# A pre-norm linear-attention block with a gated feed-forward on one core: small steps and three gelu sums moved to VectorE, one input transfer moved to another queue, new orders on all engines

## The chip, the cores and the metric

The kernel runs on one core of a Trainium2 chip. The time is device microseconds of one execution. PE is TensorE, PEld its weight loads, DVE is VectorE, ACT is ScalarE, POOL is GpSimd and SP is SyncE, which only issues transfers here; a q behind a name is the queue that issues from that engine.

## The reference

x has the shape 4 x 1024 x 128 in fp32. All weights are 128 x 128, there are 16 heads of depth 8, and `_layernorm` has no gain.

```python
h = _layernorm(x)                                   # eps 1e-5
q = elu(h @ Wq + bq) + 1;  k = elu(h @ Wk + bk) + 1;  v = h @ Wv + bv
k = k / sqrt(sum(k * k, per head) + 1e-6)
attn = (q @ k^T) @ v                                # per head, no softmax
y = h + attn @ Wo + bo
x1 = x + layernorm(y, eps 1e-6) * gamma + beta
h3 = _layernorm(x1)
scores = h3 @ w_router                              # per batch, the 768 largest of 1024 tokens
out = x1 + where(token kept, gelu(h3 @ w_block), h3)
```

## The kernel before

The 4096 tokens are eight groups (u, or unit) of four tiles of 128 tokens; a batch (b) is two groups. The program is written by hand with one instruction list per engine; semaphores are the only link between the lists, and each list runs in order. So the order of each engine is just the order of the calls in the source, and an instruction that waits holds up all that stands behind it on its engine.

For each group the work is as follows. VectorE takes mean and squares of x (`bn_x`, L789), GpSimd makes the variance and its power -0.5 (`roots1`, L378 and L379), VectorE or ScalarE normalises (`normalise1`, L798 or L517), TensorE transposes the tiles (L1152) and multiplies by the key and query weights (L1183, L1175), ScalarE takes the exponentials, VectorE forms keys and queries (`k_half`, `q_half`), and key norms come from ScalarE and VectorE. The keys are multiplied by their norms (`scale_k`, 128x512): on GpSimd for groups 0 to 5 (L401), on VectorE for 6 and 7 (L832), as the letters of `KEYS_BY` say. For each batch TensorE multiplies tokens by keys (`attention_matrix`, L1192), then by the value and output weights, and gives y for each group (`y_half`, L1216 and L1217). The squares of y come from ScalarE or VectorE (`y_stats`, `Y_STATS`), their roots from GpSimd (`roots2`, L415 and L416), and VectorE multiplies by gamma and adds the residual (`residual`, L876). The residual stream waits in `xb_sb`, into which beta is added by transfers of GpSimd's queue (`add_beta`, L395).

x1 is normalised a third time: statistics on VectorE (L883), variance and power on GpSimd (`roots3`, L430 and L431), then three small GpSimd instructions (`affine3`, L439 to L441) that make gain and shift, with which ScalarE forms h3 + x1 (`norm_sum`, L621). TensorE multiplies by the block and router weights, ScalarE takes gelu (L614), and GpSimd adds x1 to it (`gelu_sum`, L446, 128x512).

The 256 least tokens of a batch are found by ranks. VectorE compares each score with all later ones (`compare`, L908: eight per batch, 128x1024 down to 128x128, fp32 in and bf16 out), masks the diagonal blocks (`mask_own`, L917), and TensorE sums the results; ScalarE copies one part of the sums (`copy_sums`, L635). VectorE turns the ranks into flags (`drop_first`, L921, and `drop_last`, L926, 128x4 each) and replaces dropped tokens (`merge`, L931). SyncE stores each group as soon as it is merged. The last batch goes in halves, last half first (`FINE`).

`BANK_USES` names, for each of the eight PSUM banks, its uses in order; a use waits until the one before it has been read (`take`).

Of the kernel before, what the change touches and what calls it, by code (L numbers as in the profile page):

```python
# [20 lines left out]
def preln_linear_attention_mod_ffn(nc, x, wq, bq, wk, bk, wv, bv, wo, bo, gamma, beta, w_router, w_block, out):  # L21
# [18 lines left out]
    ROOT_GROUPS = ((0,), (1,), (2, 3), (4, 5), (6, 7))  # L40
    FINE = (3,)
    OWN_BY = 'DDDD'
    KEYS_BY = 'PPPPPPDD'
    Y_STATS = 'ADADDDDA'
# [6 lines left out]
    with ExitStack() as ctx:  # L51
# [3 lines left out]
        def sem(name):  # L55
# [31 lines left out]
        minus_r1, shift1 = sb("minus_r1", [P, B * T]), sb("shift1", [P, B * T])  # L87
        minus_r3, shift3, gain3 = sb("minus_r3", [P, B * T]), sb("shift3", [P, B * T]), sb("gain3", [P, B * T])
# [60 lines left out]
        yg_done, x1_done, x1_stats_done = sem("yg_done"), sem("x1_done"), sem("x1_stats_done")  # L149
        r3_done, affine_done = sem("r3_done"), sem("affine_done")  # L150
# [7 lines left out]
        gelu_sums, merged = sem("gelu_sums"), sem("merged")  # L158
# [3 lines left out]
            (("hf", 1), ("q", 2), ("k", 6), ("y", 0), ("xt", 1), ("z", 1), ("xt", 3), ("z", 5), ("z", 12),  # L162
             ("s", 7), ("ra", 2),),
            (("hf", 0), ("k", 0), ("k", 2), ("q", 5), ("wz", 0), ("s", 1), ("xt", 4), ("z", 4), ("xt", 5),
             ("s", 2), ("sums", 1), ("s", 4), ("sums", 3), ("ra", 1),),
            (("k", 1), ("h", 5), ("M", 0), ("y", 1), ("xt", 0), ("z", 2), ("z", 7), ("xt", 7), ("sums", 2),
             ("z", 15), ("sums", 6),),
            (("wp", 0), ("k", 3), ("h", 6), ("k", 7), ("z", 0), ("M", 3), ("s", 3), ("rb", 0), ("z", 14),
             ("ra", 3),),
            (("h", 1), ("q", 1), ("k", 5), ("M", 2), ("y", 4), ("y", 6), ("z", 8), ("z", 11), ("z", 13),  # L170
             ("rb", 3),),
            (("q", 0), ("q", 3), ("h", 7), ("rp", 0), ("q", 7), ("s", 0), ("z", 6), ("ra", 0), ("rb", 1),
             ("rb", 2),),
            (("h", 3), ("q", 4), ("q", 6), ("y", 3), ("y", 5), ("y", 7), ("xt", 6), ("z", 10), ("s", 6),
             ("sums", 5), ("sums", 7),),
            (("h", 2), ("h", 4), ("k", 4), ("M", 1), ("y", 2), ("xt", 2), ("z", 3), ("sums", 0), ("z", 9),
             ("s", 5), ("sums", 4),),
        )
        place = {use: (n, at) for n, uses in enumerate(BANK_USES) for at, use in enumerate(uses)}
# [1293 lines left out]
```

## Time and profile before

| | us |
|---|---|
| median of 2 runs | 95.96 (95.45 to 96.46) |
| profiled execution | 96.03 |
| its span, first to last instruction | 94.3 |
| VectorE busy in the span | 83.0 (88%) |
| TensorE busy | 82.3 (87%) |
| GpSimd busy | 67.8 (72%) |
| ScalarE busy | 66.8 (71%) |

Busy time is the time in which an engine executes; register work, semaphores and the issue of transfers are not in it. A share near 90% of two engines says that both are close to being the bound, not which of them is it in which part. The granted TensorE clock is 0.978 of full speed on average.

### The profile page before, as it was taken

To read this page: it belongs to the slowest core of one execution; us is meant where nothing else is said; L and a number is where in the kernel's file an instruction comes from. 1 tells how busy PE (TensorE), PEld (TensorE's weight loads), DVE (VectorE), ACT (ScalarE), POOL (GpSimd) and SP (SyncE) were. 2 spreads that over 40 slices of the span, in tenths; PEclk is the share of its full clock that TensorE was granted. 3 is DMA by queue.
4 is the path that set the end of the run, shared out by engine and by line. 5 is a ranking of instruction groups with operands and counts; after the bars stand their busy time and mean duration, and the time that the engine had idled before them with its cause. 6 is when DMAs were issued, how large, how long until landed. Compare 5 with 4: busy or idle time off the path is not lost.

```text
span 94.3 us, 2399 instructions
## 1 busy us (share of the span) xinstructions
PE 82.3 (87%) x814; PEld 70.1 (74%) x816; DVE 83.0 (88%) x225; ACT 66.8 (71%) x178; POOL 67.8 (72%) x124
## 2 busy tenths in 40 slices
PE   4994968989999999999999999998979999896810
PEld 1352646864779998999999889997868988675700
DVE  4326999999989798999999999989997999999850
ACT  5003499999898994555999899978443999981900
POOL 5352789796979986788888898999988388760000
PEclk9999999999999999999999999999975999999998
DMA  0899979969990399900000000000000210300796
GB/s 28 246 309 285 219 229 302 288 108 140 142 133 7 37 140 139 126 10 0 0 0 7 0 0 0 0 0 3 7 0 0 66 56 8 103 7 0 201 280 186
DMA packets 18113, 8.99 MB, mean 95 GB/s; under 512 B 819, under 2 KB 18102, under 8 KB 18102
## 3 DMA queue, kind: packets, MB, share of 16 engines
q1 hardware_dynamic: 12704, 6.23, 24.4%
q0 software_dynamic: 4160, 2.10, 20.5%
q10 hardware_dynamic: 1238, 0.53, 2.0%
q8 instruction: 6, 0.10, 0.4%
q14 instruction: 5, 0.04, 0.1%
HBM read 4.66 MB, written 2.10 MB: 72 GB/s over the span
## 4 chain that ended last, share of the span: by engine, by line
DVE 27%; PE 27%; POOL 20%; ACT 7%; issue 6%; DMA 5%; ACTq 2%; DVEq 1%
DVE beats L908 8%; POOL r L416 6%; PE bank L1175 5%; POOL r L431 5%; DMA x_sb<-in_L_attn_x_dram 5%; DVE bn L789 5%; DVE norm_sb L798 5%; PE bank L1192 4%; PE bank L1217 3%; PE bank L1183 3%; PE bank L1216 3%; POOL x_sb L446 3%; PE bank L1299 2%; ACT x_sb L614 2%; PE bank L1244 2%
## 5 line engine op out<-in xcount | busy, mean ns | idle before, releaser
L908 DVE TENSOR_SCALAR beats<-s_row,s_col 128x1024 bf16<-128x1024 f32 (+7 forms) x32 | 18.7, 640 | 0.0
L446 POOL TENSOR_TENSOR x_sb<-x_sb,xb_sb 128x512 f32<-128x512 f32 x8 | 11.6, 1460 | 3.3 <-ACT x_sb L614 3.3
L621 ACT ACTIVATE norm_sb<-xb_sb,shift,gain 128x128 f32<-128x128 f32 x32 | 13.2, 498 | 0.2 <-POOL shift L441 0.2
L1216 PE MATMUL bank<-M_sb,qT 128*128 128x128 f32 x64 | 12.4, 276 | 0.0
L1217 PE MATMUL bank<-back,hT 128*128 128x128 f32 x64 | 12.4, 275 | 0.0
L614 ACT ACTIVATE x_sb<-bank,r 128x128 f32<-128x128 f32 x32 | 9.5, 377 | 1.0 <-DVE s_col L891 1.0
L1216 PEld LDWEIGHTS bank<-M_sb,qT 128*128 128x128 f32 x64 | 9.8, 192 | 0.5 <-ACT M_sb L584 0.4
L1235 PE MATMUL bank<-wz_c,hT 128*128 128x129 f32 x64 | 9.6, 291 | 0.3 <-ACT x_sb L614 0.3
L1217 PEld LDWEIGHTS bank<-back,hT 128*128 128x128 f32 x64 | 9.7, 192 | 0.0
L431 POOL TENSOR_TENSOR r<-var,minus_half 128x4 f32<-128x4 f32 x8 | 9.1, 1136 | 0.7
L416 POOL TENSOR_TENSOR r<-var,minus_half 128x4 f32<-128x4 f32 x8 | 8.2, 1024 | 0.7
L1235 PEld LDWEIGHTS bank<-wz_c,hT 128*128 128x128 f32 x64 | 8.3, 200 | 0.4 <-issue 0.4
L1183 PE MATMUL bank<-w_c,hT 128*128 128x128 f32 x56 | 7.4, 278 | 0.8 <-ACT hT L539 0.8
L876 DVE SCALAR_TENSOR_TENSOR xb_sb<-bank,r,xb_sb 128x128 f32<-128x128 f32 x28 | 7.8, 338 | 0.3 <-issue 0.3
L1183 PEld LDWEIGHTS bank<-w_c,hT 128*128 128x128 f32 x56 | 6.9, 192 | 1.5 <-ACT hT L539 1.3
L1192 PE MATMUL bank<-k_sb,norm_sb 128*128 128x128 f32 x64 | 7.8, 275 | 0.0
L1175 PE MATMUL bank<-hT,w_c 128*128 128x512 f32 x16 | 7.7, 593 | 0.0
L1192 PEld LDWEIGHTS bank<-k_sb,norm_sb 128*128 128x128 f32 x64 | 7.5, 192 | 0.0
L401 POOL TENSOR_TENSOR k_sb<-k_sb,k_rnorm 128x512 f32<-128x512 f32 x6 | 6.3, 1075 | 1.5 <-DVE k_rnorm L826 1.5
L1256 PE MATMUL bank<-ident,beats 128*128 128x128 bf16 x108 | 7.0, 221 | 0.3 <-issue 0.3
L628 ACT COPY s_row<-bank 128x512 f32<-128x512 f32 x8 | 4.6, 591 | 3.2 <-PE bank L1244 3.2
L789 DVE BATCH_NORM_STATS2 bn<-x_sb 128x6 f32<-128x256 f32 x14 | 5.0, 423 | 2.1 <-DMA x_sb<-in_L_attn_x_dram 2.1
(134 smaller groups left out, 225.3 us busy)
## 6 DMA issues: line engine op xcount, KB each, us to landing
xb_sb<-in_L_attn_x_dram SPq DMA_DIRECT2D x4, 512.0 KB, 7.1
xb_sb<-beta_sb POOLq DMA_DIRECT2D x4, 512.0 KB, 8.5
out_dram<-x_sb SPq DMA_DIRECT2D x7, 256.0 KB, 2.6
x_sb<-in_L_attn_x_dram SPq DMA_DIRECT2D x6, 256.0 KB, 5.6
x_sb<-in_L_attn_x_dram SPq DMA_DIRECT2D x2, 128.0 KB, 2.7
x_sb<-in_L_attn_x_dram ACTq DMA_DIRECT2D x1, 256.0 KB, 4.8
out_dram<-x_sb SPq DMA_DIRECT2D x1, 128.0 KB, 2.9
out_dram<-x_sb ACTq DMA_DIRECT2D x1, 128.0 KB, 2.9
```

Source lines behind the costliest of these rows:

```text
L416: nc.gpsimd.tensor_tensor(r2[:, t0:t1], var2[:, t0:t1], minus_half[:].to_broadcast([P, TH]), ALU.pow).then_inc(r2_done, 1)
L431: nc.gpsimd.tensor_tensor(r3[:, t0:t1], var3[:, t0:t1], minus_half[:].to_broadcast([P, TH]), ALU.pow).then_inc(r3_done, 1)
L446: nc.gpsimd.tensor_tensor(x_sb[:, a:a + TH], x_sb[:, a:a + TH], xb_sb[:, a:a + TH], ALU.add).then_inc(gelu_sums, 1)
L614: last = nc.scalar.activation(x_sb[:, t], bank_of(("z", n))[:, j * (P + 1):j * (P + 1) + P], ACT.Gelu_apprx_tanh, scale=r3[:, t:t + 1])
L621: last = nc.scalar.activation(norm_sb[:, t], xb_sb[:, t], ACT.Identity, bias=shift3[:, t:t + 1], scale=gain3[:, t:t + 1])
L908: nc.vector.tensor_scalar(beats[:, b % 2, J, P * J:T * P], s_row[:, b, P * J:T * P], s_J, None, ALU.is_le).then_inc(beats_done, 1)
L1175: nc.tensor.matmul(take(("q", u)), w_c[:, 0:P], hT[:, u], start=True, stop=True).then_inc(q_full, 1)
L1183: last = nc.tensor.matmul(o[:, t * P:(t + 1) * P], hT[:, u, t * P:(t + 1) * P], w_c[:, P:2 * P], start=True, stop=True)
L1192: last = nc.tensor.matmul(o[:, 0:P], norm_sb[:, T * b + t], k_sb[:, 2 * b + t // TH, t % TH], start=(t == 0), stop=(t == T - 1))
L1216: nc.tensor.matmul(o, qT[:, u, t * P:(t + 1) * P], M_sb[:, b], start=True, stop=False)
L1217: last = nc.tensor.matmul(o, hT[:, u, t * P:(t + 1) * P], back[:], start=False, stop=True)
L1235: last = nc.tensor.matmul(o[:, j * (P + 1):(j + 1) * (P + 1)], hT[:, u, t * P:(t + 1) * P], wz_c[:], start=True, stop=True)
```

## The change

- SyncE's queue now issues all seven groups behind the first, in order; the second group was issued by ScalarE before.
- The small steps around the powers go from GpSimd to VectorE: the variances (`variances2`, `variances3`), gain and shift (`affine3`, two instructions where there were three) and the shift of the first normalisation (`shifts1`, one for two). GpSimd keeps the powers.
- The gelu sums of groups 5, 6 and 7 go to VectorE (`GELU_SUM_BY`).
- All key products are GpSimd's, and the squares of y of group 1 are ScalarE's.
- The orders of the lists of all engines but SyncE are new, and so is the table of banks. The own blocks of the last batch are counted last half first.

```diff
+    GELU_SUM_BY = 'PPPPPDDD'
-    KEYS_BY = 'PPPPPPDD'
-    Y_STATS = 'ADADDDDA'
+    KEYS_BY = 'PPPPPPPP'
+    Y_STATS = 'AAADDDDA'
...
-                elif u != 1:
+                    sp.dma_start(w_sb[:, 2 * P:3 * P], wv).then_inc(w_in, 16)
+                else:
                     sp.dma_start(x_sb[:, TH * u:TH * u + TH, :], x_v[b, :, a:a + TH, :]).then_inc(x_in[u], 16)
-                if u == 0:
-                    sp.dma_start(w_sb[:, 2 * P:3 * P], wv).then_inc(w_in, 16)
...
-            act.dma_start(x_sb[:, TH:T, :], x_v[0, :, TH:T, :]).then_inc(x_in[1], 16)
...
             def roots3(u):
                 t0, t1 = TH * u, TH * u + TH
-                _, m2 = stats(bn3, t0, t1)
-                pool.wait_ge(x1_stats_done, u + 1)
-                link(nc.gpsimd.tensor_scalar(var3[:, t0:t1], m2, 1.0 / D, LN_EPS, ALU.mult, ALU.add))
+                pool.wait_ge(var3_done, u + 1)
                 nc.gpsimd.tensor_tensor(r3[:, t0:t1], var3[:, t0:t1], minus_half[:].to_broadcast([P, TH]),
                                         ALU.pow).then_inc(r3_done, 1)
...
+            def variances3(u):
+                t0, t1 = TH * u, TH * u + TH
+                _, m2 = stats(bn3, t0, t1)
+                dve.wait_ge(x1_stats_done, u + 1)
+                nc.vector.tensor_scalar(var3[:, t0:t1], m2, 1.0 / D, LN_EPS, ALU.mult, ALU.add).then_inc(var3_done, 1)
+
+            def affine3(u):
+
+                t0, t1 = TH * u, TH * u + TH
+                mean, _ = stats(bn3, t0, t1)
+                dve.wait_ge(r3_done, u + 1)
+                nc.vector.tensor_scalar(gain3[:, t0:t1], r3[:, t0:t1], 1.0, None, ALU.add)
+                nc.vector.scalar_tensor_tensor(out=shift3[:, t0:t1], in0=mean, scalar=-1.0, in1=r3[:, t0:t1], op0=ALU.mult,
+                                               op1=ALU.mult).then_inc(affine_done, 1)
+
+            def gelu_sum(u):
+                a = TH * u
+                dve.wait_ge(gelu_done, 2 * u + 2)
+                nc.vector.tensor_tensor(x_sb[:, a:a + TH], x_sb[:, a:a + TH], xb_sb[:, a:a + TH],
+                                        ALU.add).then_inc(sums_dve, 1)
...
         BANK_USES = (
-            (("hf", 1), ("q", 2), ("k", 6), ("y", 0), ("xt", 1), ("z", 1), ("xt", 3), ("z", 5), ("z", 12),
+            (("wp", 0), ("k", 0), ("h", 4), ("q", 2), ("q", 6), ("xt", 2), ("z", 5), ("s", 2), ("z", 12),
```

The front: these rows are the queue of SyncE at its start before, then after. The names are the tensors written and read.

```order
L299 DMA x_sb<-in_L_attn_x_dram 128x2x128 x2
L303 DMA w_sb<-in_L_attn_Wv_dram 128x128
L301 DMA x_sb<-in_L_attn_x_dram 128x4x128 x6
L304 DMA wo_sb<-in_L_attn_Wo_dram 128x128
L305 DMA beta_sb<-in_L_attn_beta_dram 128x128
```

```order
L307 DMA x_sb<-in_L_attn_x_dram 128x2x128 x2
L308 DMA w_sb<-in_L_attn_Wv_dram 128x128
L310 DMA x_sb<-in_L_attn_x_dram 128x4x128 x7
L311 DMA wo_sb<-in_L_attn_Wo_dram 128x128
L312 DMA beta_sb<-in_L_attn_beta_dram 128x128
```

Seven full groups follow the value weights instead of six, and the first of them is group 1 instead of group 2.

The middle: GpSimd's list around the roots of y (r2) and of x1 (r3) of the first groups, before and then after.

```order
L431 TENSOR_TENSOR r3<-var3,minus_half 128x4
L415 TENSOR_SCALAR var2<-bn2 128x4
L416 TENSOR_TENSOR r2<-var2,minus_half 128x4
L439 TENSOR_SCALAR gain3<-r3 128x4
L440 TENSOR_SCALAR minus_r3<-r3 128x4
L441 TENSOR_TENSOR shift3<-bn3,minus_r3 128x4
L430 TENSOR_SCALAR var3<-bn3 128x4
```

```order
L413 TENSOR_TENSOR r2<-var2,minus_half 128x4
L420 TENSOR_TENSOR xb_sb<-norm_sb,xb_sb 128x512
L400 TENSOR_TENSOR k_sb<-k_sb,k_rnorm 128x512 x2
L413 TENSOR_TENSOR r2<-var2,minus_half 128x4 x2
L426 TENSOR_TENSOR r3<-var3,minus_half 128x4 x2
L413 TENSOR_TENSOR r2<-var2,minus_half 128x4 x2
L432 TENSOR_TENSOR x_sb<-x_sb,xb_sb 128x512 x2
```

Only powers, products and sums of 128x512 stay on GpSimd; the key products of batch 3 stand behind the residual of group 0 and ahead of the roots of y group 2.

The end: VectorE's list from the last compares to the last merge, before and then after.

```order
L908 TENSOR_SCALAR beats<-s_row,s_col 128x640
L917 TENSOR_TENSOR beats<-beats,later16 128x4x128
L921 TENSOR_SCALAR dropped<-bank 128x4
L917 TENSOR_TENSOR beats<-beats,later16 128x4x128
L926 TENSOR_SCALAR dropped<-bank 128x4
L921 TENSOR_SCALAR dropped<-bank 128x4
L931 COPY_PREDICATED x_sb<-dropped,norm_sb 128x512 x4
L926 TENSOR_SCALAR dropped<-bank 128x4
L931 COPY_PREDICATED x_sb<-dropped,norm_sb 128x512
```

```order
L918 TENSOR_SCALAR beats<-s_row,s_col 128x640
L936 TENSOR_SCALAR dropped<-bank 128x4
L846 TENSOR_SCALAR gain3<-r3 128x4
L847 SCALAR_TENSOR_TENSOR shift3<-bn3,r3 128x4
L927 TENSOR_TENSOR beats<-beats,later16 128x4x128
L941 COPY_PREDICATED x_sb<-dropped,norm_sb 128x512
L927 TENSOR_TENSOR beats<-beats,later16 128x4x128
L941 COPY_PREDICATED x_sb<-dropped,norm_sb 128x512
L853 TENSOR_TENSOR x_sb<-x_sb,xb_sb 128x512 x2
L936 TENSOR_SCALAR dropped<-bank 128x4
L931 TENSOR_SCALAR dropped<-bank 128x4
L941 COPY_PREDICATED x_sb<-dropped,norm_sb 128x512
```

Two of the four merges have gone up between the compares, the affine step of group 7 has come in ahead of the masks, and the two gelu sums stand where the merges were.

## Rows read from the trace of the kernel before

**Rows 1.** Stretches; each engine's busy us and instructions, clock, DMA share, GB/s

```profile
7.80:36.90 29.10, 26.16 (x183) 21.46 (x184) 27.79 (x71) 24.76 (x62) 24.02 (x44) 1.00 0.95 166
36.90:65.00 28.10, 27.40 (x247) 26.12 (x246) 27.62 (x86) 22.87 (x70) 24.94 (x42) 1.00 0.14 17
65.00:85.40 20.40, 18.95 (x300) 16.86 (x300) 19.85 (x47) 14.91 (x40) 15.47 (x23) 0.92 0.10 29
85.40:91.10 5.70, 3.30 (x72) 2.86 (x70) 5.21 (x15) 2.72 (x6) 0.00 (x0) 1.00 0.55 157
...
35.00:40.00 5.00, 5.00 (x42) 4.52 (x41) 4.67 (x13) 2.67 (x14) 3.53 (x6) 1.00 1.23 133
```

**Rows 2.** Start, us, what; then issues at 2.3 and 2.8 with us to landing

```profile
2.30 3.61 SPq L301 DMA_DIRECT2D x_sb<-in_L_attn_x_dram  x6
5.09 0.60 DVE L782 TENSOR_SCALAR norm_sb<-x_sb,bn,r 128x127 f32<-128x127 f32 x2 [0.62 <-POOL r L370]
7.82 0.76 DVE L789 BATCH_NORM_STATS2 bn<-x_sb 128x6 f32<-128x256 f32 x2 [2.12 <-DMA x_sb<-in_L_attn_x_dram]
...
x_sb<-in_L_attn_x_dram SPq DMA_DIRECT2D x1, 256.0 KB, 3.4
...
x_sb<-in_L_attn_x_dram SPq DMA_DIRECT2D x1, 256.0 KB, 4.4
```

**Rows 3.** The chain that ended last, up to 41 us: start, us, what

```profile
2.97 4.83 DMA x_sb<-in_L_attn_x_dram
...
20.94 3.44 PE bank L1175 x8
```

**Rows 4.** VectorE's waits: us in total, times, longest

```profile
DVE k_tmp L824 <- ACT k_tmp L576: 0.9, 2, 0.6
```

**Rows 5.** VectorE in order of time, from 73 us

```profile
73.02 0.16 DVE L921 TENSOR_SCALAR dropped<-bank 128x4 int32<-128x4 f32 x1 [0.55 <-PE bank L1284]
73.10 0.15 DVE L926 TENSOR_SCALAR dropped<-bank 128x4 int32<-128x4 f32 x1
```

**Rows 6.** VectorE in order of time, from 36.9 and from 47.8 us

```profile
36.87 0.76 DVE L843 BATCH_NORM_STATS2 bn<-bank 128x6 f32<-128x256 f32 x2 [0.22 <-PE bank L1217]
...
47.78 1.28 DVE L832 TENSOR_TENSOR k_sb<-k_sb,k_rnorm 128x512 f32<-128x512 f32 x2
48.98 0.75 DVE L843 BATCH_NORM_STATS2 bn<-bank 128x6 f32<-128x256 f32 x2
```

**Rows 7.** GpSimd in order of time, from 42.3, 54.3 and 57.8 us

```profile
42.35 0.20 POOL L430 TENSOR_SCALAR var<-bn 128x4 f32<-128x4 f32 x1
42.63 1.01 POOL L431 TENSOR_TENSOR r<-var,minus_half 128x4 f32<-128x4 f32 x1
...
54.31 1.27 POOL L446 TENSOR_TENSOR x_sb<-x_sb,xb_sb 128x512 f32<-128x512 f32 x1
...
57.86 1.04 POOL L431 TENSOR_TENSOR r<-var,minus_half 128x4 f32<-128x4 f32 x1
```

**Rows 8.** Compares by shape in 55-58.8, 58.2-60, 73.8-78, 78.9-80.7, 80.8-85.5: us, mean ns

```profile
L908 DVE TENSOR_SCALAR beats<-s_row,s_col 128x768 bf16<-128x768 f32 x1 | 0.6, 606 | 0.0
...
L908 DVE TENSOR_SCALAR beats<-s_row,s_col 128x256 bf16<-128x256 f32 x1 | 0.3, 339 | 0.0
...
L908 DVE TENSOR_SCALAR beats<-s_row,s_col 128x768 bf16<-128x768 f32 x1 | 1.6, 1631 | 0.0
...
L908 DVE TENSOR_SCALAR beats<-s_row,s_col 128x256 bf16<-128x256 f32 x1 | 1.4, 1351 | 0.0
...
L908 DVE TENSOR_SCALAR beats<-s_row,s_col 128x768 bf16<-128x768 f32 x1 | 1.6, 1632 | 0.0
```

**Rows 9.** VectorE in order of time, from 58.3 us

```profile
58.32 0.46 DVE L908 TENSOR_SCALAR beats<-s_row,s_col 128x512 bf16<-128x512 f32 x1
```

**Rows 10.** VectorE in order of time, from 86.3 us

```profile
86.26 2.59 DVE L931 COPY_PREDICATED x_sb<-dropped,norm_sb 128x512 f32<-128x512 int32 x4
...
89.18 0.16 DVE L926 TENSOR_SCALAR dropped<-bank 128x4 int32<-128x4 f32 x1 [0.34 <-PE bank L1284]
```

## Prediction: what the change does to the time

> **What bounds the kernel now.** I began with the table of stretches [rows 1]: it shows for each stretch how long every engine was busy. VectorE (DVE) works 27.79 of 29.10 us from 7.8 to 36.9, 27.62 of 28.10 us up to 65, 19.85 of 20.40 us up to 85.4 and 5.21 of 5.70 us up to 91.1. That is 80.5 of 83.3 us. It is idle for long only at the two ends: before 7.82, where it waits for x, and behind 91.0, where the last stores land. ScalarE (ACT) and GpSimd (POOL) have much more room, and TensorE (PE) is as full as VectorE in the middle, 27.40 us up to 65. So I then looked at how the front is released. VectorE sat 2.12 us in front of the statistics of the second x group, until its transfer landed at 7.8 [rows 2]; that transfer was the first link of the chain of waits, with 4.83 us [rows 3]. From there the chain goes through VectorE, and then through PE (the step at 20.94 stands for 19 us of such steps, up to 39.7) [rows 3]. PE begins that stretch only when VectorE has normalised, so both engines hang on the same start. The waits of VectorE behind it are small: 0.9 us on key norms, 0.55 and 0.34 us on the ranks [rows 4, 5, 10]. My reading: one early start that shifts everything, then VectorE's own work, then a fixed store. The sum therefore counts VectorE's microseconds and nothing else, and asks of each other engine only whether it keeps up.
>
> **The front.** The second group moves from the fifth issue behind the weights on ScalarE's queue (issued at 2.97, landed 4.8 us later) to the place on SyncE's queue where the third group stood, issued at 2.30, landed 3.4 us later, at 5.7 [rows 2]. VectorE is free at 5.7, since the first normalisation starts at 5.09 and takes 0.60 us [rows 2]. That would be 2.1 us earlier than 7.82. The groups behind it are issued one place later, and the one in the second place landed 4.4 us after its issue at about 2.8 [rows 2], that is at 7.2, with ScalarE's transfer running beside it. VectorE asks for it at about 7.0. I take 0.2 us off: **-1.9 us**, between 0 and -2.1. PE has to follow: it does the first transpose ahead of the bias product, and both are done before 7.8, so the first keys can start with the second half of group 0. The masks of GpSimd take the place of two add_beta transfers beside the late normalisations; as PE sets that stretch, I count nothing for it.
>
> **Small steps.** Eight variances of y, eight of x1, eight gains, eight shifts and two first shifts come to VectorE: 34 instructions. The nearest rows are the two comparisons of 128x4, 0.16 and 0.15 us long, that start 0.08 us apart [rows 5]. So one costs about 0.07 us if other work follows, and 0.15 us if the next instruction waits for its result. The order puts other work behind nearly all of them, so 34 x 0.07 = **+2.4 us**; the high end is 34 x 0.15 = 5.1 us. On GpSimd each pair of variance and power takes 1.3 us (42.35 to 43.64) [rows 7]; all but the power goes off an engine that is not the bound, and I give it no gain, only the certainty that it keeps up: its load from 36.9 to 65 falls from 24.9 us [rows 1] by 12 variances of 0.28 us (42.35 to 42.63 [rows 7]) and four groups of gains and shifts, against 2.1 us of two more key products.
>
> **Key products and one set of squares.** The two key products of batch 3 leave VectorE, which was occupied from 47.78 to 48.98 [rows 6]: **-1.2 us**. On GpSimd they take about 2.1 us; they stand ahead of the roots of y group 2, which wait behind them. VectorE has two statistics, one product with gamma, one more statistics and a second product in between, some 3.7 us, against 2.1 + 1.1 us on GpSimd, so the cover holds by 0.5 us; if it were gone, residual(2) would wait what is over. The statistics of y group 1 go to ScalarE: 0.76 us for the pair [rows 6], less what overlaps the next, **-0.7 us**. ScalarE was free then (2.7 us busy of 5 from 35 to 40, [rows 1]).
>
> **The gelu sums.** Three sums of 128x512 come to VectorE. The nearest rows are the two key products of the same shape and type, 0.60 us each [rows 6]: **+1.8 us**. But each of these sums on GpSimd ran beside VectorE's compares, and there one compare was stretched. A compare of 128x768 takes 0.61 us in batch 0; beside the sum it took 1.63 us, in two stretches; one of 128x256 took 1.35 us where another took 0.34 us [rows 8]. The excess is a little less than GpSimd's sum takes where it meets no compare, 1.27 us [rows 7]. The three sums of groups 5, 6 and 7 thus cost VectorE 1.02 + 1.01 + 1.03 = 3.1 us although they are not its work. Moved, they cost 0.60 each and nobody is left on GpSimd at that time: **-3.1 us**. The low bound is 0 (the sums that stay meet more compares than now, one each), the high bound -3.1. I take the full value, since nothing long is left on GpSimd behind the sum of group 4.
>
> Here the Trainium skill (SBUF — State Buffer, section "Who interferes with whom") bears: VectorE and GpSimd share one pair of ports, and whichever comes first keeps it for its whole instruction. By that rule the stretched compares are as expected, and the trace agrees: 1.63 against 0.61 us [rows 8]. The same rule speaks against the change: a small tensor_scalar on VectorE would wait for any GpSimd instruction. The rows say otherwise for the powers: a compare started at 58.32, 0.46 us after a power that ran from 57.86 for 1.04 us, and took 0.46 us, its usual time [rows 7, 9]. By the rows the sum is 93.3 us, by the rule 99.3 us (the last rival); I follow the rows.
>
> **The end.** The merges of groups 2 to 5 go between and behind the compares, and two gelu sums stand ahead of drop_last(3). Before, four merges (2.59 us) filled the time in which PE did the last products, and VectorE then waited 0.34 us [rows 10]. Now 1.2 us of sums and one merge fill it. PE has less to do after the last mask, since the products of compare (3,0) and (3,1) are ahead of the own blocks in its queue; ScalarE has the last norm_sum behind affine3(7) and both copies of sums behind that, 1.65 + 0.6 + 0.6 us. After affine3(7) VectorE has two masks, two merges and two sums, 0.7 + 1.3 + 1.2 = 3.2 us, so it is about level with ScalarE. No gain and no loss. The store behind it stays 3.2 us (94.3 less 91.1, the end of the last stretch of [rows 1]).
>
> **The sum.** -1.9 + 2.4 - 1.2 - 0.7 + 1.8 - 3.1 = -2.7 us. The profiled execution took 96.03 us with a span of 94.3 us; it stands 0.07 us above the median of 95.96 us. 96.0 - 2.7 = **93.3 us**. A measurement of this kernel can tell about 2% from no change, that is 94.0 and 97.9 us.
>
> **Rivals.**
> - *The idle time goes too* (faster). New orders could also take out the 0.9 + 0.55 + 0.34 = 1.8 us of waits [rows 4, 5, 10]: drop_first(0) stands behind a whole batch of compares now, so its 0.55 us is covered. 93.3 - 1.8 = 91.5 us. Against it: each new order has waits of its own.
> - *The hops between engines* (no change). A variance goes from VectorE to GpSimd for the power and back for the gain, and each residual waits for it. Before, variance and power lay on one queue. Between variances2(4) and residual(4) VectorE has two products with gamma, 1.2 us, and GpSimd needs 1.02 us plus the crossing; this is tight. If eight residuals wait 0.25 us each, that is 2.0 us: 95.3 us. For it: the tight places. Against it: GpSimd has more room than before.
> - *x does not come earlier* (the change does not do what it says). If the transfers share one bandwidth and group 1 still lands at 7.8, the term of -1.9 falls away: 95.2 us. Against it: the same place on the same queue landed at 5.7 [rows 2].
> - *Small steps blocked by GpSimd* (slower). 24 of the small steps are tensor_scalars between SBUF operands. If a power holds them as a gelu sum holds a compare, each that meets one waits half of 1.02 us, 0.5 us. With half of them, 12 x 0.5 = 6 us: 99.3 us. It makes the kernel slower by 2% from nine such meetings on (97.9 - 93.3 = 4.6 us). Against it: the compares beside powers [rows 7, 9]. This is the rule of the Trainium skill named above.
>
> **Chances.** Forecast 0.44; idle time goes 0.17; hops 0.22; x not earlier 0.08; blocked 0.09. Faster by over 2%: 0.44 + 0.17 = 0.61; within 2%: 0.22 + 0.08 = 0.30; slower: 0.09. The range goes from 91.5 us, the first rival, to 96.0 us, which takes in the hops and the missing x with 0.7 us over for small steps that cost more than 0.07 us, and leaves out the blocked case.
>
> **What would show it.** The statistics of group 1 should start at about 5.7, without a DMA wait; VectorE's share should be higher than 88%, with small steps 0.07 us apart and at most 0.3 us of waits for powers at any residual; no compare behind the sum of group 4 should take over 0.75 us; the key products on VectorE should be gone and attention_matrix(3) not wait for keys; the first compare should start near 53.3 instead of 55.2. I would be wrong if PE fell idle between 20 and 50, for what it loses there comes back nowhere, or if ScalarE, with y statistics and the late norm_sum, became the last to finish.

## The result, and the profile after

| | us |
|---|---|
| before, median of 10 executions | 95.83 (95.32 to 97.45) |
| after, median of 11 executions | 91.38 (91.05 to 91.70) |
| ratio | 0.9533 [0.9504, 0.9561] |
| profiled execution, and its span | 91.15, 89.4 |
| VectorE busy | 80.8 (90%) |

The change makes the kernel faster by 4.7% (4.45 us). The prediction said 93.3 us and a range from 91.5: the direction is right, the time is 1.9 us lower than said and just outside the range, and the gain (4.45 instead of 2.7 us) is 1.8 us larger.

The table of stretches of the kernel after, with the columns of [rows 1]:

```profile
5.70:36.90 31.20, 29.51 (x203) 23.87 (x203) 28.96 (x80) 26.93 (x72) 24.76 (x41) 1.00 1.08 188
36.90:65.00 28.10, 27.17 (x267) 26.47 (x267) 28.07 (x103) 21.41 (x68) 21.48 (x20) 1.00 0.03 4
65.00:81.00 16.00, 14.61 (x262) 13.02 (x263) 16.00 (x53) 14.39 (x39) 3.61 (x3) 1.00 0.18 52
81.00:86.50 5.50, 3.32 (x75) 3.00 (x73) 5.41 (x16) 3.22 (x8) 0.00 (x0) 0.96 0.49 143
```

VectorE's busy time is the number ahead of the third bracket. Behind 36.9 it is busy in 49.48 of 49.60 us; before, in 52.68 of 54.20 us [rows 1]. So the span can be added up along VectorE alone. The kernel after is cut at 5.70 here, and its statistics of group 1 start at 5.81, so the first row has 0.1 us too much of the gain and the third 0.1 us too little:

| VectorE's time, us | before | after | difference | forecast |
|---|---|---|---|---|
| up to the cut at the statistics of group 1 | 7.8 | 5.7 | -2.1 | -1.9 |
| idle from there to 36.9 | 1.3 | 2.2 | +0.9 | 0 |
| busy from there to the last merge | 80.5 | 78.4 | -2.0 | -0.8 |
| idle from 36.9 to the last merge | 1.5 | 0.1 | -1.4 | 0 |
| behind the last merge | 3.2 | 2.9 | -0.3 | 0 |
| span | 94.3 | 89.4 | -4.9 | -2.7 |

The front. VectorE after, in order of time from 5.19, to be read against [rows 2]:

```profile
5.19 0.60 DVE L757 TENSOR_SCALAR norm_sb<-x_sb,bn,r 128x127 f32<-128x127 f32 x2 [0.72 <-POOL r L377]
5.81 0.77 DVE L764 BATCH_NORM_STATS2 bn<-x_sb 128x6 f32<-128x256 f32 x2
6.49 0.59 DVE L757 TENSOR_SCALAR norm_sb<-x_sb,bn,r 128x127 f32<-128x127 f32 x2
```

The statistics of group 1 follow the first normalisation without a wait; the 2.12 us in brackets are gone.

The compares. VectorE's groups after, by shape (us in total, mean ns), and then the same three shapes before:

```profile
L918 DVE TENSOR_SCALAR beats<-s_row,s_col 128x768 bf16<-128x768 f32 x4 | 2.4, 612 | 0.0
...
L918 DVE TENSOR_SCALAR beats<-s_row,s_col 128x128 bf16<-128x128 f32 x4 | 2.1, 531 | 0.0
...
L918 DVE TENSOR_SCALAR beats<-s_row,s_col 128x256 bf16<-128x256 f32 x4 | 1.4, 341 | 0.0
```

```profile
L908 DVE TENSOR_SCALAR beats<-s_row,s_col 128x768 bf16<-128x768 f32 x4 | 4.5, 1118 | 0.0
...
L908 DVE TENSOR_SCALAR beats<-s_row,s_col 128x256 bf16<-128x256 f32 x4 | 2.4, 594 | 0.0
...
L908 DVE TENSOR_SCALAR beats<-s_row,s_col 128x128 bf16<-128x128 f32 x4 | 1.1, 274 | 0.0
```

All 32 compares take 15.6 us instead of 18.7: the -3.1 us of the forecast. One is still stretched, by the sum of group 4, which stays on GpSimd; it was of 128x512 before and is of 128x128 now.

The own masks (`mask_own`). They were in no term of the prediction. Mask (0,1) on VectorE before, and what GpSimd did then, in order of time:

```profile
64.44 1.25 DVE L917 TENSOR_TENSOR beats<-beats,later 128x512 bf16<-128x512 bf16 x1
```

```profile
62.91 2.50 POOL L446 TENSOR_TENSOR x_sb<-x_sb,xb_sb 128x512 f32<-128x512 f32 x2
```

The same two after:

```profile
60.43 0.41 DVE L927 TENSOR_TENSOR beats<-beats,later 128x512 bf16<-128x512 bf16 x1
```

```profile
60.73 2.50 POOL L432 TENSOR_TENSOR x_sb<-x_sb,xb_sb 128x512 f32<-128x512 f32 x2
```

Before, the mask began inside the two sums of groups 2 and 3 (62.91 to 65.41) and took 1.25 us; after, it begins 0.3 us ahead of them and takes 0.41. That is 0.84 us of VectorE, won by a change of order.

The small steps. VectorE after, from 40.9 and from 45.7, and GpSimd after, from 39.5:

```profile
40.90 0.77 DVE L833 TENSOR_SCALAR var<-y_sq 128x4 f32<-128x4 f32 x1
41.59 0.69 DVE L860 TENSOR_TENSOR bank<-bank,gamma_sb 128x512 f32<-128x512 f32 x1
...
45.72 0.15 DVE L846 TENSOR_SCALAR gain<-r 128x4 f32<-128x4 f32 x1
45.79 0.15 DVE L847 SCALAR_TENSOR_TENSOR shift<-bn,r 128x4 f32<-128x4 f32 x1
45.87 0.15 DVE L901 TENSOR_TENSOR s_col<-bank,r 128x2 f32<-128x2 f32 x1
```

```profile
39.53 2.11 POOL L400 TENSOR_TENSOR k_sb<-k_sb,k_rnorm 128x512 f32<-128x512 f32 x2 [1.08 <-DVE k_rnorm L801]
```

Gain and shift start 0.07 us apart, as forecast. But the variance of group 2 at 40.90 took 0.77 us: it came while the key product of batch 3 ran on GpSimd (39.53 to 41.64), and ended with it. One more, at 32.54, took 0.33 us.

The end. VectorE after, from 83.6, against [rows 10]:

```profile
83.64 1.29 DVE L853 TENSOR_TENSOR x_sb<-x_sb,xb_sb 128x512 f32<-128x512 f32 x2
84.83 0.16 DVE L936 TENSOR_SCALAR dropped<-bank 128x4 int32<-128x4 f32 x1
84.91 0.16 DVE L931 TENSOR_SCALAR dropped<-bank 128x4 int32<-128x4 f32 x1
85.03 1.39 DVE L941 COPY_PREDICATED x_sb<-dropped,norm_sb 128x512 f32<-128x512 int32 x3
```

Both comparisons of ranks follow the sums without a wait. The 0.34 us of [rows 10] and the 0.55 us of [rows 5] are gone. The second belongs in part to the one execution that was profiled. Here are PE's busy time and clock before, in the stretches ahead of that wait (columns as in [rows 1]):

```profile
68.00:70.00 2.00, 1.21 (x15) 0.99 (x13) 2.00 (x5) 1.51 (x5) 1.83 (x2) 0.94 0.00 0
70.00:72.00 2.00, 2.00 (x13) 1.74 (x12) 2.00 (x8) 0.59 (x1) 1.66 (x6) 0.50 0.00 0
72.00:74.00 2.00, 2.00 (x27) 1.94 (x27) 1.45 (x7) 1.06 (x4) 0.96 (x1) 0.71 0.00 0
```

PE was busy for 1.21 of 2 us and then ran at 0.50 of full speed (1.2 instead of 2.4 GHz), and the ranks came late. The profiled execution of a variant with the same program behind the front (o_masks_first, below) had full clock there, no such wait, and a span of 93.7 us, although its PE was no busier from 68 to 70:

```profile
68.00:70.00 2.00, 1.21 (x13) 0.99 (x10) 2.00 (x5) 1.40 (x5) 1.83 (x2) 1.00 0.00 0
70.00:72.00 2.00, 1.16 (x13) 0.96 (x12) 2.00 (x9) 0.59 (x1) 1.67 (x6) 1.00 0.00 0
```

So some 0.5 us of the 4.9 between the two spans can be the clock of one execution. The medians are 4.45 us apart: the profiled execution before is 0.20 us above its median, the one after 0.23 us below.

A ratio compares only the undisturbed executions while a median is of all, so the two can disagree below (n_x_by_act and n_small_twice most), and the profiled executions of n_x_by_act, o_x_and_sums and n_both hold a disturbed stretch, so that these three are judged by their ratios alone.

### The profile page after: what moved, and what is told of

Its sections match the earlier page's. It is cut to its first block, busy times and chain, and to the rows that moved or that the text cites. A ratio compares the mean times of both kernels' runs of the same rounds, so it can differ in the third digit from the quotient of the medians.

```text
span 89.4 us, 2395 instructions
## 1 busy us (share of the span) xinstructions
PE 79.0 (88%) x814; PEld 68.0 (76%) x816; DVE 80.8 (90%) x258; ACT 67.2 (75%) x186; POOL 52.9 (59%) x79
## 4 chain that ended last, share of the span: by engine, by line
DVE 48%; PE 32%; DMA 5%; issue 4%; SPq 3%; ACT 2%; DVEq 1%; POOL 1%
DVE beats L918 11%; PE bank L1219 6%; DVE xb_sb L886 5%; DMA x_sb<-in_L_attn_x_dram 5%; PE bank L1211 5%; DVE x_sb L941 5%; DVE bn L893 4%; PE bank L1252 4%; PE bank L1228 4%; PE bank L1253 4%; DVE norm_sb L773 4%; DVE bn L764 3%; PE bank L1271 3%; DVE beats L927 2%; DVE bn L818 2%
## 5 line engine op out<-in xcount | busy, mean ns | idle before, releaser
L918 DVE TENSOR_SCALAR beats<-s_row,s_col 128x1024 bf16<-128x1024 f32 (+7 forms) x32 | 15.6, 541 | 0.0
L400 POOL TENSOR_TENSOR k_sb<-k_sb,k_rnorm 128x512 f32<-128x512 f32 x8 | 9.3, 1255 | 2.7 <-DVE k_rnorm L801 2.7
L1271 PE MATMUL bank<-wz_c,hT 128*128 128x129 f32 x64 | 8.5, 278 | 0.0
L1271 PEld LDWEIGHTS bank<-wz_c,hT 128*128 128x128 f32 x64 | 7.7, 192 | 0.0
L394 POOL DMA_DIRECT2D xb_sb<-beta_sb x4 | 7.0, 2061 | 0.1
L1292 PEld LDWEIGHTS bank<-ident,beats 128*128 128x128 bf16 x108 | 6.2, 97 | 0.9 <-DVE beats L918 0.8
L432 POOL TENSOR_TENSOR x_sb<-x_sb,xb_sb 128x512 f32<-128x512 f32 x5 | 6.5, 1298 | 0.5 <-ACT x_sb L588 0.5
```

What stands on the lines that cost most here:

```text
L400: nc.gpsimd.tensor_tensor(out_keys, keys, norms, ALU.mult).then_inc(keys_pool, 1)
L918: nc.vector.tensor_scalar(beats[:, b % 2, J, P * J:T * P], s_row[:, b, P * J:T * P], s_J, None, ALU.is_le).then_inc(beats_done, 1)
L1271: last = nc.tensor.matmul(o[:, j * (P + 1):(j + 1) * (P + 1)], hT[:, u, t * P:(t + 1) * P], wz_c[:], start=True, stop=True)
L1292: last = nc.tensor.matmul(o[:, n * P:(n + 1) * P], beats[:, b % 2, J, I * P:(I + 1) * P], ident16[:], start=(I == J), stop=(I == T - 1))
```

## The experiments

Names in "n_" start from the kernel after, names in "o_" from the kernel before. Each ratio is to runs of the kernel before on the same chip; the kernel after has 0.9533 in the result and 0.9550 in n_again, so a difference from it is often given with two values.

| kernel | ratio [95%] | median us | span us |
|---|---|---|---|
| n_again | 0.9550 [0.9515, 0.9586] | 91.37 | 89.6 |
| o_x_by_sp | 0.9862 [0.9817, 0.9906] | 94.70 | 92.9 |
| o_sums_dve | 0.9771 [0.9741, 0.9802] | 93.53 | 91.8 |
| o_x_and_sums | 0.9656 [0.9626, 0.9686] | 92.46 | |
| o_masks_first | 0.9989 [0.9962, 1.0017] | 95.61 | 93.7 |
| o_mask_early | 0.9860 [0.9807, 0.9913] | 94.26 | 92.6 |
| o_three | 0.9521 [0.9485, 0.9558] | 91.03 | 89.5 |
| o_three_y | 0.9549 [0.9515, 0.9584] | 91.35 | 90.0 |
| n_x_by_act | 0.9721 [0.9671, 0.9771] | 94.19 | |
| n_sums_pool | 0.9904 [0.9863, 0.9944] | 94.83 | 92.2 |
| n_sums_earlier | 0.9645 [0.9614, 0.9675] | 92.32 | 90.8 |
| n_mask_late | 0.9606 [0.9573, 0.9639] | 91.95 | 90.6 |
| n_small_twice | 0.9906 [0.9861, 0.9951] | 95.93 | 93.2 |
| n_keys_dve | 0.9677 [0.9641, 0.9714] | 92.33 | 90.6 |
| n_var_later | 0.9491 [0.9473, 0.9508] | 90.67 | 89.0 |
| n_sum4_dve | 0.9548 [0.9515, 0.9581] | 91.42 | 90.2 |
| n_both | 0.9531 [0.9470, 0.9591] | 91.22 | |

**n_again** is the kernel after, unedited.

> The changed kernel once more, unedited, as the measure for the three edits beside it. Every theory expects its ratio to the kernel before again, 0.953, some 91.4 us.

The same as in the result, within the intervals; 0.955 is the reference of the runs on its chip.

### The early x group

**n_x_by_act** puts the transfer back.

```diff
-                else:
+                elif u != 1:
                     sp.dma_start(x_sb[:, TH * u:TH * u + TH, :], x_v[b, :, a:a + TH, :]).then_inc(x_in[u], 16)
...
+            act.dma_start(x_sb[:, TH:T, :], x_v[0, :, TH:T, :]).then_inc(x_in[1], 16)
```

> The changed kernel with the second x group issued on ScalarE's queue again, all orders as they are. Theory (VectorE's own time counts in full from the arrival of that group on): its statistics start near 7.8 instead of 5.8 us and the end moves by the same 2.0 us, to about 93.4 us. Rival (the new orders have slack behind the front, TensorE and ScalarE being the bound up to 37 us): less than half of it arrives, below 92.4 us.

The ratio is 0.017 above that of n_again, or 1.6 us: less than the 2.0 us of the theory, more than the 1.0 us of the rival.

**o_x_by_sp** makes the reverse edit in the kernel before.

```diff
-                elif u != 1:
+                    sp.dma_start(w_sb[:, 2 * P:3 * P], wv).then_inc(w_in, 16)
+                else:
...
-            act.dma_start(x_sb[:, TH:T, :], x_v[0, :, TH:T, :]).then_inc(x_in[1], 16)
```

> The kernel before with the second x group moved to SyncE's queue and nothing else. Theory (the front counts in full, whatever the orders): group 1's statistics start at 5.8 instead of 7.8 us, -2.0 us, 93.8 us. Rival (the old order of ScalarE, whose first normalisation waits for GpSimd, and the old order of TensorE hold it back): -1.0 us or less.

Only 1.3 us came. VectorE of this kernel, then ScalarE:

```profile
5.80 0.76 DVE L787 BATCH_NORM_STATS2 bn<-x_sb 128x6 f32<-128x256 f32 x2
...
15.00 0.69 DVE L807 SCALAR_TENSOR_TENSOR k_sb<-exp_k,bank 128x512 f32<-128x512 f32 x1 [1.04 <-ACT exp_k L553]
```

```profile
12.74 1.65 ACT L515 ACTIVATE norm_sb<-x_sb,shift,r 128x127 f32<-128x127 f32 x4
14.29 0.67 ACT L553 ACTIVATE exp_k<-bank,minus 128x512 f32<-128x512 f32 x1
```

The statistics started 2.0 us earlier, and in the old orders VectorE then waited 1.04 us for an exponential that stood behind a normalisation on ScalarE. An early start is worth what the next wait leaves of it.

### The gelu sums

**n_sums_pool** gives the three sums back to GpSimd.

```diff
-    GELU_SUM_BY = 'PPPPPDDD'
+    GELU_SUM_BY = 'PPPPPPPP'
...
             roots3(7)
+            gelu_sum(5)
+            gelu_sum(6)
+            gelu_sum(7)
```

> The changed kernel with the gelu sums of groups 5, 6 and 7 on GpSimd again. Theory (a sum on GpSimd holds up one compare of VectorE by about 1.0 us, on VectorE it costs 0.6 us): +3.1 - 1.8 = +1.3 us if all three meet a compare, 92.7 us, and the trace shows compares of over 1.3 us. Rival (the sums only filled time in which VectorE would wait for the ranks): 91.4 us or less, and no stretched compare.

VectorE, then GpSimd, of this kernel:

```profile
77.12 3.31 DVE L921 TENSOR_SCALAR beats<-s_row,s_col 128x512 bf16<-128x512 f32 x4 [0.44 <-ACT s_row L605]
...
87.30 0.16 DVE L939 TENSOR_SCALAR dropped<-bank 128x4 int32<-128x4 f32 x1 [0.56 <-PE bank L1320]
87.78 0.16 DVE L934 TENSOR_SCALAR dropped<-bank 128x4 int32<-128x4 f32 x1 [0.32 <-PE bank L1320]
```

```profile
77.69 2.65 POOL L432 TENSOR_TENSOR x_sb<-x_sb,xb_sb 128x512 f32<-128x512 f32 x2 [5.36 <-ACT x_sb L591]
```

The same four compares take 1.26 us in the kernel after; two sums on GpSimd make them 3.31. The third sum costs 1.0 us more, VectorE saves 1.8 us of sums, and three waits (0.44, 0.56, 0.32) come back: 2.05 + 1.0 - 1.8 + 1.3 = +2.6 us, as between the spans of this kernel and of n_again; by the ratio it is +3.4 us. The profiled execution is the quickest of twelve (93.98 us, the median is 94.83), so 2.6 is the low end, and what the others lose besides stands in no row. So the sums are worth more than the difference of their own times, by what they fill.

**o_sums_dve** moves only the sums in the kernel before.

```diff
             mask_own(2, 1)
+            gelu_sum(5)
...
             merge(4)
+            gelu_sum(6)
             merge(5)
+            gelu_sum(7)
             drop_last(3)
...
```

> The kernel before with the gelu sums of groups 5, 6 and 7 on VectorE and nothing else: the first behind the own blocks of batch 2, the others between the last merges. Theory (each costs 0.6 us and frees a compare of 1.0 us): -3.1 + 1.8 = -1.3 us, 94.5 us, and no compare over 0.75 us but the one beside the sum of group 4. Rival (the end is held by TensorE and ScalarE, so the two late sums add in full and the compares' gain is waited away): 95.8 us or more.

It won 2.2 us; the compares fell from 18.7 to 15.6 us here too, and both waits for ranks were gone. The first of them, 0.55 us, is missing in the traces of o_x_by_sp, o_masks_first and o_mask_early too, which leave the sums where they were. So of the 0.9 us beyond the forecast only the second, 0.34 us, can be put down to the sums by these rows; the rest stays open.

**n_sums_earlier** keeps sums 6 and 7 on VectorE but does them earlier, when no engine is late.

```diff
             merge(3)
+            gelu_sum(6)
+            gelu_sum(7)
...
             merge(5)
-            gelu_sum(6)
-            gelu_sum(7)
             drop_last(3)
```

> The changed kernel with the gelu sums of groups 6 and 7 on VectorE between the last compares instead of ahead of drop_last(3). The amount of VectorE's work is the same. Theory (where they stand they fill 0.9 us in which VectorE would wait for the last ranks): +0.9 us, 92.3 us, with waits at the last two drops. Rival (the ranks are ready by then in any case): 91.4 us and no wait.

```profile
85.87 0.16 DVE L936 TENSOR_SCALAR dropped<-bank 128x4 int32<-128x4 f32 x1 [0.57 <-PE bank L1320]
86.35 0.16 DVE L931 TENSOR_SCALAR dropped<-bank 128x4 int32<-128x4 f32 x1 [0.32 <-PE bank L1320]
```

VectorE of this kernel waits 0.89 us for the last ranks, and its ratio is 0.010 to 0.011 above the kernel after: 0.9 to 1.1 us. The two sums, 1.2 us of work, thus cost about 0.3 us where they stand. The prediction charged all of it.

**o_x_and_sums** has both edits in the kernel before.

> The kernel before with both the x transfer and the three gelu sums moved. If VectorE's time is the bound throughout, the two effects add: -2.0 - 1.3 = -3.3 us, 92.5 us. If either stretch is held by another engine, the sum is smaller than that of the two single runs.

0.9656 against 0.9862 x 0.9771 = 0.9636: they add, nearly.

### The masks

**o_masks_first** tests another relief of the new orders: GpSimd makes the masks ahead of both `add_beta`, and the second of these stands behind the first two key products.

```diff
             shifts1(4)
+            masks()
             add_beta(0)
-            add_beta(1)
             scale_k(0)
             scale_k(1)
-            masks()
+            add_beta(1)
```

> The kernel before with only GpSimd's order changed at the front: masks ahead of the add_beta transfers, which then stand beside and behind the first key products. Theory (the descriptor work of add_beta holds up VectorE's normalisations, since both want the same port): the eight normalisations between 18 and 22 us take 2.2 instead of 3.1 us, and the time falls by up to 0.9 us, to 94.9 us. Rival (TensorE sets this stretch): the normalisations are shorter, the time is the same within 0.3 us.

The late normalisations of VectorE, grouped by line, in this kernel and in the kernel before:

```profile
L798 DVE TENSOR_SCALAR norm_sb<-x_sb,bn,r 128x127 f32<-128x127 f32 x20 | 5.6, 356 | 0.0
```

```profile
L798 DVE TENSOR_SCALAR norm_sb<-x_sb,bn,r 128x127 f32<-128x127 f32 x20 | 6.5, 441 | 0.0
```

VectorE won 0.9 us and the kernel nothing (0.9989). PE, in this kernel:

```profile
25.35 2.02 PE L1192 MATMUL bank<-k_sb,norm_sb 128*128 128x128 f32 x16 [0.42 <-POOL k_sb L401]
```

The relief reached PE: one of its two waits for normalisations (0.36 us) is gone, and it was ready for this `attention_matrix` at 24.9, against 25.5 before. Then it waited for the first key products. They ended at 25.25 on GpSimd instead of 24.28, since the edit puts masks and an `add_beta` ahead of them. So most of the relief went into a wait that the edit itself made, and what the relief alone is worth stays open. The kernel after has the same relief (6.5 to 5.7) and 0.9 us more idle time before 36.9, in the second line of the table above; that the one became the other is not shown.

**o_mask_early** moves `mask_own(0, 1)` in the kernel before from behind the residuals 6 and 7 to ahead of them; **n_mask_late** moves it back in the kernel after.

```diff
+            mask_own(0, 1)
             residual(6)
             residual(7)
-            mask_own(0, 1)
```

> The kernel before with mask_own(0, 1) ahead of the two residuals. Theory (port, VectorE is the bound): the mask takes 0.41 instead of 1.25 us, -0.8 us. Rival (the residuals of groups 6 and 7, one mask later, move the scores and with them the end): no change or up to +0.4 us.

> The changed kernel with mask_own(0, 1) moved back behind the two residuals on VectorE, where the kernel before had it. There it meets GpSimd's gelu sum. Theory (both read two SBUF operands through one port): the mask takes 1.25 instead of 0.41 us and the time rises by 0.8 us, to 92.2 us. Rival (it is only the order that matters, and TensorE's sums wait for nothing else): 91.4 us and a mask of 0.41 us.

VectorE of o_mask_early:

```profile
61.92 0.41 DVE L917 TENSOR_TENSOR beats<-beats,later 128x512 bf16<-128x512 bf16 x1
```

One line moved up by two makes the kernel before 1.3 us faster. The mask accounts for 0.84 us, and a wait of 0.34 us at the residuals, which went with it, for most of the rest. In the kernel after the reverse costs 0.5 to 0.7 us, for 0.46 us more of masks (the mask takes 0.88 us there): less than the 0.8 us expected, as it meets only the end of the sums.

### Small steps and key products

**n_small_twice** does each of the 34 small steps twice, once into a spare tile.

```diff
+                nc.vector.tensor_scalar(spare[:, 1, t0:t1], m2, 1.0 / D, ATTN_EPS, ALU.mult, ALU.add)
                 nc.vector.tensor_scalar(var2[:, t0:t1], m2, 1.0 / D, ATTN_EPS, ALU.mult, ALU.add).then_inc(var2_done, 1)
...
```

> The changed kernel with each of the 34 small steps on VectorE done a second time into a spare tensor. Theory (0.07 us each where other work follows): +2.4 us, 93.8 us. Rival (0.15 us each, the full length of the instruction): +5.1 us, 96.5 us. If the small steps lie in waits: no change.

VectorE, then GpSimd, of this kernel:

```profile
53.59 0.15 DVE L852 TENSOR_SCALAR gain<-r 128x4 f32<-128x4 f32 x1
53.66 1.26 DVE L853 SCALAR_TENSOR_TENSOR spare<-bn,r 128x4 f32<-128x4 f32 x1
54.84 0.15 DVE L855 SCALAR_TENSOR_TENSOR shift<-bn,r 128x4 f32<-128x4 f32 x1
```

```profile
53.64 1.26 POOL L433 TENSOR_TENSOR x_sb<-x_sb,xb_sb 128x512 f32<-128x512 f32 x1 [0.41 <-ACT x_sb L589]
```

The span is 3.6 us above that of n_again (by the ratio 3.4 us): 34 x 0.07 = 2.4 us, and 1.1 us for one spare shift that met a gelu sum and ended with it. The term of +2.4 us was right for steps that meet nobody.

**n_keys_dve** puts the key products of batch 3 back on VectorE, behind `x1_stats(1)`.

```diff
-    KEYS_BY = 'PPPPPPPP'
+    KEYS_BY = 'PPPPPPDD'
```

> The changed kernel with the key products of batch 3 on VectorE again, behind the statistics of x1 group 1. Theory (1.2 us of VectorE's time; the variance that waited 0.7 us behind a GpSimd product there may be free again): +0.6 to +1.2 us, 92.0 to 92.6 us. Rival (GpSimd's queue was the tight one there, and residual 2 now waits less): 91.4 us.

It cost 1.2 us by the ratio. Its product takes 1.28 us, and the variance of group 2 is back at 0.16 us. By these rows alone it would be +0.6 us. The span is 1.0 us above that of n_again, and 0.4 us of this are longer waits for x at the front (0.8 against 0.4 us). Where the rest of the 1.2 us of the ratio comes from stays open.

**n_var_later** moves one line: the variance of group 2 behind `y_gamma(2)`.

```diff
-            variances2(2)
             y_gamma(2)
+            variances2(2)
```

> The changed kernel with the variance of y group 2 behind the product with gamma of the same group, not ahead of it. Its trace shows this variance 0.77 us long while GpSimd's product of keys runs. Theory (it waits for the port, and VectorE's time counts): the variance takes 0.16 us and the time falls by 0.6 us, to 90.8 us. Rival (what follows waits for the power, which cannot start earlier): unchanged, 91.4 us, and a wait at residual 2.

VectorE, then GpSimd, of this kernel:

```profile
41.10 0.69 DVE L860 TENSOR_TENSOR bank<-bank,gamma_sb 128x512 f32<-128x512 f32 x1
41.69 0.17 DVE L833 TENSOR_SCALAR var<-y_sq 128x4 f32<-128x4 f32 x1
```

```profile
39.73 2.11 POOL L400 TENSOR_TENSOR k_sb<-k_sb,k_rnorm 128x512 f32<-128x512 f32 x2 [1.08 <-DVE k_rnorm L801]
```

The product with gamma, which reads a bank, covers the end of the key product and is not held; the variance takes 0.17 us. Its median is 90.67 us (90.46 to 90.74), 0.7 us below that of the kernel after (91.05 to 91.70) and the lowest of the study; by the ratios the gain is 0.4 to 0.6 us.

**n_sum4_dve** takes the last long sum from GpSimd, behind compare (2,7) on VectorE; **n_both** joins it with n_var_later.

```diff
-    GELU_SUM_BY = 'PPPPPDDD'
+    GELU_SUM_BY = 'PPPPDDDD'
...
             compare(2, 7, 1)
+            gelu_sum(4)
```

> The changed kernel with the gelu sum of group 4 on VectorE too, behind the last compare of batch 2. Theory: one compare of 128x128 falls from 1.3 to 0.27 us, the sum costs 0.6 us: -0.4 us, 91.0 us. Rival (the compare's stretch was covered): +0.6 us.

The stretched compare is gone (15.6 to 14.5 us), and the time is the same. Stretches of this kernel:

```profile
72.00:74.00 2.00, 0.90 (x20) 0.83 (x20) 2.00 (x10) 1.15 (x3) 0.00 (x0) 0.89 0.00 0
74.00:76.00 2.00, 2.00 (x16) 1.88 (x15) 1.73 (x6) 0.73 (x2) 0.00 (x0) 0.50 0.35 104
```

PE had 0.90 of 2 us of work, its clock then fell to 0.50, and VectorE waited 0.74 us for score rows and 0.41 us for ranks. In the kernel after PE has 1.61 us of work in 72 to 74 and keeps its clock. Four of the six executions of n_sum4_dve have a mean clock of 0.98 to 0.99 and take 90.88 to 91.52 us; the two at 0.96 and 0.97 take 92.07 and 92.36.

> The changed kernel with both edits, the later variance and the sum of group 4 on VectorE. Theory: they add, -1.0 us, 90.4 us.

The profiled execution of n_both shows the same fall. Three of its six executions have a mean clock of 0.97 and take 91.61 to 91.89 us; the other three have 0.98 or 0.99 and take 90.46 to 90.83 us, as n_var_later does (90.46 to 90.74). So the fall costs about 1.1 us where it comes, and where it does not come the sum of group 4 still gains nothing that can be measured: its forecast of -0.4 us failed there too. Why is open. Another place for that sum has no measured time.

### What the whole is made of

**o_three** is the kernel before with the early x group, the three sums and the early mask, and nothing else of the change: the diffs of o_x_by_sp, o_sums_dve and o_mask_early together.

> The kernel before with three edits and nothing else: the second x group on SyncE's queue, the gelu sums of groups 5 to 7 on VectorE (0.9656 of the time before for the two together), and the own mask (0,1) ahead of the residuals, where no GpSimd sum runs beside it (0.986 alone). The small steps stay on GpSimd. Theory 1: these parts add, since VectorE's time counts everywhere behind the front; then the ratio is 0.9656 x 0.986 = 0.952, some 91.2 us, as fast as the changed kernel, and what the change does besides (34 small steps +2.4 and 0.6 for a blocked one, key products -1.2, y squares -0.7, its new orders) comes to about nothing. Theory 2: the gains overlap, since the two share one wait for the last ranks and one fall of TensorE's clock; then the mask brings under 0.5 us here and the ratio is 0.960 or more, and the new orders of the change are worth at least 0.7 us.

Theory 1: 0.9521, where 0.952 was expected; the interval (0.9485 to 0.9558) says that the last digits agree by luck. Three edits of a few lines in the old orders give the whole gain. Small steps, key products, squares of y and the other new orders together come to nothing that can be measured. Which of them pays for the small steps isn't shown, as no run has them without the rest.

**o_three_y** adds the squares of y group 1 on ScalarE.

```diff
-    Y_STATS = 'ADADDDDA'
+    Y_STATS = 'AAADDDDA'
...
             copy_M(1)
+            y_stats(1)
...
-            y_stats(1)
-            y_gamma(1)
             scale_y(0)
+            y_gamma(1)
```

> o_three with one part of the change more: ScalarE takes the squares of y group 1 (behind copy_M(1)), VectorE's two statistics (0.76 us) are gone and scale_y(0) stands ahead of y_gamma(1). The small steps stay on GpSimd. Theory 1 (VectorE's time counts here as elsewhere): -0.7 us against o_three, 90.3 us, ratio 0.945. Theory 2 (the chain of the roots sets this place): in o_three the roots of group 0 are ready at 36.4 and the residual of group 1 starts at 38.90; with ScalarE's squares, done near 37.35, GpSimd's variance and power end near 38.7, so the residual comes only some 0.2 us earlier, VectorE waits the rest, and the ratio is 0.950 (90.8 us).

```profile
34.60 1.27 DVE L813 TENSOR_REDUCE k_ssq<-k_sb 128x64 f32<-128x512 f32 x2
36.93 1.13 DVE L862 SCALAR_TENSOR_TENSOR norm_sb<-bank,r,gamma_sb 128x128 f32<-128x128 f32 x4 [1.07 <-POOL r L415]
```

Theory 2: VectorE of this kernel turns the 0.7 us it was relieved of into a wait of 1.07 us for the roots, and the ratio is not lower than that of o_three (0.9549 against 0.9521).

## Why the prediction was wrong in size

**What failed: the gelu sums and "The end".** The prediction priced the sums at +1.8 - 3.1 = -1.3 us and the end at "no gain and no loss". Its -3.1 us was right, 18.7 to 15.6. Its +1.8 us was right as busy time, but two of the three sums stand where VectorE would otherwise wait for the last ranks. Measured, the sums gain 2.2 us in the old orders (o_sums_dve) and 2.6 to 3.4 us in the new ones (n_sums_pool), not 1.3; n_sums_earlier shows 0.9 us of it as waits filled. The prediction had these waits as its first rival, "The idle time goes too" (91.5 us), and named 0.34 and 0.55 us of them, but its sum held the new waits to be as large as the old. VectorE's waits behind 36.9 were 0.1 us in all.

**What was missing: a stretched instruction that is no compare.** The prediction looked for the cost of GpSimd's sums only in the compares [rows 8] and put the masks at nothing. Mask (0,1) took 1.25 instead of 0.41 us beside one, and the change moves it away. o_mask_early puts the worth at 1.3 us in the old orders, n_mask_late at 0.5 to 0.7 in the new. A list of all VectorE shapes with their longest and shortest time would have shown it beforehand.

**The front** was right in its start (5.81 where 5.7 was said) and overrated in its worth: a gain of 1.3 us in the old orders and 1.6 in the new, where 1.9 was said. The masks of GpSimd beside the normalisations, which the prediction counted at nothing since PE sets that stretch, gained nothing in o_masks_first either, but there PE waited for late key products, so the reason isn't shown.

**The small steps** cost +2.4 us as forecast where they met nobody (n_small_twice, by copies of them), and 0.4 to 0.6 us more for the one that met the last key products (n_var_later). So the last rival, "Small steps blocked by GpSimd", was true of that step, and by 0.17 us of the one at 32.54, but of products and not of the powers. Its count has a slip: nine meetings of 0.5 us are 4.5 us, and the 4.6 us that it names take ten. The hops between engines, the second rival, cost nothing: no residual waits for a power in the waits of the kernel after.

**Key products**, forecast at -1.2 us: with the held variance taken off, 0.6 us by the rows of n_keys_dve and 1.2 by its ratio. **Squares of y**, forecast at -0.7 us: no gain in the old orders (o_three_y); in the new ones not tried alone.

**The sum again, from runs.** The early x, the sums and the mask were forecast at -1.9 - 1.3 + 0 = -3.2 us and measured at 95.83 x (1 - 0.9521) = -4.6 us (o_three). The rest was forecast at +2.4 - 1.2 - 0.7 = +0.5 and measured at +0.1, the difference to -4.45. Of the 1.8 us between forecast and measured difference 1.4 are in the first and 0.4 in the second. How the second part divides between small steps, key products, squares of y and the new orders stays open. The first compare started at 54.10 (the prediction said near 53.3, and it was 55.2 before), so the stretch ahead of it won less than was said, and the stretch from it to the last merge more, 35.8 us before and 32.3 after.

## What to carry to other kernels

When an engine is full, list every instruction of it that overlaps a long one of the engine that shares its path, not only the kind that is most frequent, and price work that is moved to its end by the waits that it fills. Before a large rewrite, try the few edits that free the bound engine by themselves: here three of them gave all that the rewrite gave. Relief of the full engine just ahead of a wait for another engine buys only idle time, as the squares of y did here (o_three_y).

## What the runs showed of the hardware

- A 128x512 sum or product on GpSimd holds some VectorE instructions until it ends, even the smallest: a variance of 128x4 took 0.77 us instead of 0.16, a shift of 128x4 1.26 instead of 0.15, a mask 1.25 instead of 0.41. It doesn't hold all of them: in the kernel after, four statistics of x1 from 52.64 took 1.41 us beside a sum (52.59 to 53.86), and four from 46.60 took 1.40 us with GpSimd idle. GpSimd's powers of 128x4 held none of the steps beside them; three compares from 54.10 took their usual 1.87 us together, while the powers beside them took 1.21 us each instead of 1.02. The Trainium skill (SBUF — State Buffer, section "Who interferes with whom") has whoever comes first on the shared pair keep it for its whole instruction; the held steps agree with that, and the powers don't.
- PE's clock fell to half after 2 us in which it was busy for 1.21 us (kernel before) and 0.90 us (n_sum4_dve), and VectorE then waited 0.55 and 1.15 us. In o_masks_first PE was busy for the same 1.21 us in that stretch and for 1.16 in the next, and kept its full clock, so PE's work in these rows doesn't decide by itself when the clock falls. In n_both the executions with the lower mean clock took 1.1 us longer: work taken off VectorE can be lost again in this way.
- The same transfer in the same place landed at different times: VectorE waited for group 1 for nothing in the profiled execution of the kernel after, 0.39 us in that of n_again and 0.98 us in that of n_mask_late. An early start at the front is known to some tenths of a us only.
